# Summed adjacency stored by whole tiles of 128 destinations; the both-ways layer turns blocks of 128 by 128

## The diff under test

`sum_adj` is now one row block for each tile of 128 destinations, (T * P, T * P), with a tile's 128 destinations side by side. The first stage lays its sum out that way and writes it with one transfer for a tile in place of two; the missing second half of the last tile is set to zero. Layers 3 to 5 read four tiles of 128 columns for a group in place of eight batches of 64, and for the last group one tile (128 columns) in place of one batch (64). Layer 3 turns a block of 128 by 128 in one TensorE step instead of two of 128 by 64.

```diff
@@ -165,7 +165,7 @@
 
         edge_code = dram("edge_code", (E + KB, 1), I32)
         adj = dram("adj", (BATCHES * P, C * NB), HF)
-        sum_adj = dram("sum_adj", (BATCHES * P, T * NB), HF)
+        sum_adj = dram("sum_adj", (T * P, T * P), HF)
 
         table = dram("table", (T * P, RW), FP)
         sorted_rows = dram("sorted_rows", (T * P, RW), FP)
@@ -624,7 +624,7 @@
         hot_low = sb("hot_low_b", [P, 2, OH // RUN, P, RUN], HF)
         hot_code = sb("hot_code_b", [P, 2, OH // RUN, 2 * C, RUN], HF)
         batch = sb("batch", [P, 2, 2, C, NB], HF)
-        total = sb("total", [P, 2, 2, T, NB], HF)
+        total = sb("total", [P, 2, T, 2, NB], HF)
         sums = [sb(f"sums_b{i}", [P, P], FP) for i in range(2)]
         acc, h, h_t = sb("acc_b", [P, D], FP), sb("h_b", [P, 1, D], FP), sb("h_t_b", [P, P], FP)
         of_rel = batch[:, 1].rearrange("p h c n -> p (h c n)")[:, 0:R * T * KB].rearrange("p (r t k) -> p r t k", r=R, t=T)
@@ -727,11 +727,14 @@
                 def sum_relation(t, e, r):
 
                     n = halves(t)
-                    to = total[:, e, 0:n]
+                    to = total[:, e, :, 0:n].rearrange("p t h n -> p h t n")
                     of = lambda q: batch[:, e, 0:n, q * T:(q + 1) * T, :]
                     if r == 1:
                         wait(dve, evicted, units_before(t) + len(units(t)))
-                        wait(dve, total_out[e], (t - e) * 16)
+                        wait(dve, total_out[e], (t - e) * 8)
+                        if n == 1:
+                            dve.memset(total[:, e, :, 1], 0.0).then_inc(blanked, 1)
+                            dve.wait_ge(blanked, 5)
                         dve.tensor_tensor(to, of(0), of(1), ALU.add).then_inc(summed, 1)
                     else:
                         dve.wait_ge(summed, t * (R - 1) + (r - 1))
@@ -916,14 +919,14 @@
                                            batch[:, e, half].rearrange("p c n -> p (c n)")).then_inc(store[e], 16)
                     if has(t, 1):
                         wait_apart(sync, summed, t * (R - 1))
-                        for half in range(halves(t - 1)):
-                            sync.dma_start(sum_adj[bass.ds((t - 1) * (2 * P) + half * P, P), :],
-                                           total[:, 1 - e, half].rearrange("p t n -> p (t n)")).then_inc(total_out[1 - e], 16)
+                        sync.dma_start(sum_adj[bass.ds((t - 1) * P, P), :],
+                                       total[:, 1 - e].rearrange("p t h n -> p (t h n)")).then_inc(total_out[1 - e], 16)
 
                 passes(sync, one_pass)
-                for what in (store, total_out):
-                    sync.wait_ge(what[0], T // 2 * 32 + 16)
-                    sync.wait_ge(what[1], T // 2 * 32)
+                sync.wait_ge(store[0], T // 2 * 32 + 16)
+                sync.wait_ge(store[1], T // 2 * 32)
+                sync.wait_ge(total_out[0], (T // 2 + 1) * 16)
+                sync.wait_ge(total_out[1], T // 2 * 16)
 
 
 def overflow_edges(nc, m, number, rels, both_ways, scale, w):
@@ -1116,7 +1119,9 @@
     slots = 5 if rels == 5 else 4
     with stage(nc, f"l{number}_") as (sb, sem):
 
-        slot = [sb(f"slot{i}", [P, GB, HW * NB], HF) for i in range(slots)]
+        by_tile = rels == 1
+        COLS, WIDE = (4, P) if by_tile else (GB, NB)
+        slot = [sb(f"slot{i}", [P, COLS, HW * WIDE], HF) for i in range(slots)]
         sums = [sb(f"sums{i}", [P, GN], FP) for i in range(3)]
         acc = sb("acc", [P, 4, D], FP)
         hbuf = [sb(f"h{i}", [P, 4, D], FP) for i in range(2)]
@@ -1128,7 +1133,7 @@
         shift = sb("shift", [P, 4], FP)
         if both_ways:
 
-            column = [sb(f"column{i}", [P, 2 * HW, 4 * NB], HF) for i in range(COLUMNS)]
+            column = [sb(f"column{i}", [P, HW, 4 * P], HF) for i in range(COLUMNS)]
             column_in = [sem(f"column_in{i}") for i in range(COLUMNS)]
             column_turned, mixed = sem("column_turned"), sem("mixed")
             mix_bank = [psum[2][:, :].bitcast(HF), psum[5][:, :].bitcast(HF)]
@@ -1174,7 +1179,7 @@
 
         def size(g):
 
-            return (1, 1) if isinstance(g, int) and g == GROUPS - 1 else (GB, 4)
+            return (1, 1) if isinstance(g, int) and g == GROUPS - 1 else (COLS, 4)
 
         def bodies(eng, body):
 
@@ -1267,17 +1272,16 @@
                                 q = g * 2 + k
                                 if q >= COLUMNS:
                                     sync.wait_ge(column_turned, sum(x <= q - COLUMNS for x in halves_of_pairs(g)))
-                                b0, b1 = HALVES[k][0] * 2, min(HALVES[k][1] * 2, BATCHES)
-                                n_c = size(g)[1] * NB
-                                sync.dma_start(column[q % COLUMNS][:, 0:b1 - b0, 0:n_c],
-                                               stream.rearrange("(b p) c -> p b c", p=P)
-                                               [:, b0:b1, g * 4 * NB:g * 4 * NB + n_c]).then_inc(column_in[q % COLUMNS], 16)
+                                (t0, t1), n_c = HALVES[k], size(g)[1] * P
+                                sync.dma_start(column[q % COLUMNS][:, 0:t1 - t0, 0:n_c],
+                                               stream.rearrange("(t p) c -> p t c", p=P)
+                                               [:, t0:t1, g * 4 * P:g * 4 * P + n_c]).then_inc(column_in[q % COLUMNS], 16)
                             if is_past(here - slots + 1):
                                 wait_apart(sync, half_done, here - slots + 1)
                             a0, a1 = HALVES[k % 2]
                             of = stream.rearrange("(b p) c -> p b c", p=P)
-                            sync.dma_start(slot[hb % slots][:, 0:n, 0:(a1 - a0) * NB],
-                                           of[:, bass.ds(g * GB, n), (r * T + a0) * NB:(r * T + a1) * NB]) \
+                            sync.dma_start(slot[hb % slots][:, 0:n, 0:(a1 - a0) * WIDE],
+                                           of[:, bass.ds(g * COLS, n), (r * T + a0) * WIDE:(r * T + a1) * WIDE]) \
                                 .then_inc(arrived[hb % slots], 16)
                 bodies(sync, body)
 
@@ -1294,10 +1298,8 @@
                         pe.wait_ge(mixed, done - 1)
                     for t in range(a, end):
                         for c in range(n_c):
-                            for e in range(min(2, BATCHES - 2 * t)):
-                                out = mix_bank[done % 2][e * NB:e * NB + NB, ((t - a) * 4 + c) * P:((t - a) * 4 + c + 1) * P]
-                                one = pe.transpose(out, column[q % COLUMNS][:, 2 * (t - HALVES[k][0]) + e, c * NB:c * NB + NB],
-                                                   ident_h[:, :])
+                            out = mix_bank[done % 2][:, ((t - a) * 4 + c) * P:((t - a) * 4 + c + 1) * P]
+                            one = pe.transpose(out, column[q % COLUMNS][:, t - HALVES[k][0], c * P:c * P + P], ident_h[:, :])
                     one.then_inc(column_turned, 1)
 
                 def aggregate(i, seq, b, g):
@@ -1305,7 +1307,7 @@
                         for at in range(len(pairs)):
                             turn_column(0, at)
                     n, _ = size(g)
-                    bank = psum[BANK[b]][:, 0:n * NB].rearrange("p (b n) -> p b n", n=NB)
+                    bank = psum[BANK[b]][:, 0:n * WIDE].rearrange("p (b n) -> p b n", n=WIDE)
                     wait(pe, sums_copied, seq - BACK[b] + 1)
                     for k in range(halves):
                         hb = b * halves + k
@@ -1321,7 +1323,7 @@
                                 pe.wait_ge(mixed, g * len(pairs) + at + 1)
                             for part in range(2):
                                 one = pe.matmul(bank, now[:, a, part, :],
-                                                slot[hb % slots][:, 0:n, (a - a0) * NB:(a - a0 + 1) * NB],
+                                                slot[hb % slots][:, 0:n, (a - a0) * WIDE:(a - a0 + 1) * WIDE],
                                                 start=(k == 0 and a == 0 and part == 0),
                                                 stop=(k == halves - 1 and a == T - 1 and part == 1))
                         one.then_inc(half_done, 1)
@@ -1360,7 +1362,7 @@
                     n, k = size(g)
                     act.wait_ge(half_done, (seq + 1) * halves)
                     wait(act, w_done, seq - BACK[b] + 1)
-                    act.activation(sums[BANK[b]][:, 0:n * NB], psum[BANK[b]][:, 0:n * NB], ACT.Copy,
+                    act.activation(sums[BANK[b]][:, 0:n * WIDE], psum[BANK[b]][:, 0:n * WIDE], ACT.Copy,
                                    scale=m["unscales"][:, number:number + 1]) \
                         .then_inc(sums_copied, 1)
 
@@ -1398,10 +1400,9 @@
                             dve.wait_ge(arrived[half % slots], half // slots * 16 + 16)
                         dve.wait_ge(column_turned, done + 1)
                         for t in range(a, end):
```

(7 more changed lines are left out.)

## The program it belongs to

```
N, E, D, R = 3125, 100000, 128, 5
# block 1, three times: sums and counts by (dst, edge type)
seg = dst * R + edge_types
sums = segment_sum(h[src], seg, N * R).reshape(N, R, -1)
out = einsum('nrd,rde->ne', sums / maximum(cnt, 1), W) + h @ root + bias
# block 2: both ways
src_all, dst_all = concatenate([src, dst]), concatenate([dst, src])
nei_sum = segment_sum(h[src_all], dst_all, N)
out = h @ W_self.T + b_self + (nei_sum @ W_neig.T + b_neig)
# block 3, twice: mean over incoming edges
out = (segment_sum(h[src], dst, N) / maximum(deg, 1)[:, None]) @ W_l + b_l + h @ W_r
# block 4: a scan over the edges in order, with a gather of the sources
```

## Baseline

| what | value |
|---|---|
| median of 3 runs | 3137.97 us (3135.46 to 3139.58) |
| profiled execution, its own time | 3136.14 us |
| its span | 3134.3 us |
| TensorE matmul busy | 1667.3 us (53%) |
| VectorE busy | 2018.9 us (64%) |
| ScalarE busy | 846.8 us (27%) |
| GpSimd busy | 1035.3 us (33%) |
| granted TensorE clock, mean | 0.768 |

### Its profile

How to read it: one execution, slowest core, us unless ns; L and a number is a source line. 1 busy time by engine, 2 the same in 40 slices (tenths; PEclk the granted TensorE clock), 3 DMA queues, 4 the chain that set the end, 5 groups by cost and what they waited for, 6 DMA issues and landing times. The chain is left out here.

```text
span 3134.3 us, 49862 instructions
## 1 busy us (share of the span) xinstructions
PE 1667.3 (53%) x15126; PEld 1122.1 (36%) x15126; DVE 2018.9 (64%) x9315; ACT 846.8 (27%) x1810; POOL 1035.3 (33%) x1090
## 2 busy tenths in 40 slices
PE   1699999997999989999787880000000000000000
PEld 1499999993555545555443440000000000000000
DVE  7799999983444401112452332688888888888885
ACT  1377777760000001001001010222232322222231
POOL 6200000000000050000000056777777777777741
PEclk8799999998999999999887995555555555555555
DMA  4145455458888598884954573222222222222110
GB/s 111 56 196 236 197 211 228 188 225 300 276 272 276 185 307 292 273 272 151 338 177 149 176 238 89 55 55 54 55 54 55 54 55 54 55 54 55 51 36 14
DMA packets 271034, 483.97 MB, mean 154 GB/s; under 512 B 29120, under 2 KB 239934, under 8 KB 264454
## 3 DMA queue, kind: packets, MB, share of 16 engines
q1 hardware_dynamic: 232310, 409.22, 37.2%
q0 software_dynamic: 34624, 70.83, 8.7%
q10 hardware_dynamic: 3920, 2.03, 0.2%
HBM read 354.49 MB, written 127.54 MB: 154 GB/s over the span
## 5 line engine op out<-in xcount | busy, mean ns | idle before, releaser
L1323 PE MATMUL bank<-l_slot,parts 128*128 128x512 f16 (+1 forms) x4550 | 904.7, 357 | 41.9 <-DMA l_slot<-adj 23.1
L1676 POOL DMA_INDIRECT g_ring<-table,g_source x764 | 725.9, 950 | 261.5 <-issue 235.6
L1323 PEld LDWEIGHTS bank<-l_slot,parts 128*128 128x128 f16 x4550 | 400.1, 99 | 487.2 <-DMA l_slot<-adj 23.5
L818 ACT ACTIVATE b_batch<-bank 128x1000 f16<-128x1000 f32 (+1 forms) x400 | 393.6, 989 | 170.7 <-PE bank L857 165.3
L871 PE MATMUL bank<-b_batch,parts 128*128 128x128 f16 (+1 forms) x6250 | 402.5, 218 | 2.0 <-issue 2.0
L871 PEld LDWEIGHTS bank<-b_batch,parts 128*128 128x128 f16 x6250 | 373.0, 98 | 14.4 <-issue 2.1
L1738 ACT ACTIVATE parts<-g_ring,g_c 128x128 f32<-128x128 f32 x764 | 227.4, 386 | 410.5 <-DVE g_c L1896 410.5
L1430 DVE SCALAR_TENSOR_TENSOR l_acc<-bank,rcnt,l_acc 128x128 f32<-128x128 f32 x200 | 56.9, 344 | 425.0 <-PE bank L1334 425.0
L1486 POOL CAST place_i<-place 128x25 int32<-128x25 f32 x1 | 0.2, 205 | 980.2 <-POOLq L84 980.2
L1363 ACT ACTIVATE l_sums<-bank,unscales 128x512 f32<-128x512 f32 (+1 forms) x91 | 57.7, 634 | 948.5 <-PE bank L1323 948.5
L1912 DVE SCALAR_TENSOR_TENSOR bank<-bank,g_ab,parts 128x128 f32<-128x128 f32 x876 | 242.4, 351 | 55.3 <-ACT parts L1738 51.3
(11 more groups left out here) (297 smaller groups left out, 2109.2 us busy)
## 6 DMA issues: line engine op xcount, KB each, us to landing
l_slot<-adj SPq DMA_DIRECT2D x60, 1664.0 KB, 7.3
adj<-b_batch SPq DMA_DIRECT2D x49, 2000.0 KB, 9.7
l_slot<-adj SPq DMA_DIRECT2D x60, 1536.0 KB, 6.7
l_slot<-sum_adj SPq DMA_DIRECT2D x18, 1664.0 KB, 9.4
l_slot<-sum_adj SPq DMA_DIRECT2D x18, 1536.0 KB, 9.5
sum_adj<-b_total SPq DMA_DIRECT2D x49, 400.0 KB, 11.6
g_ring<-table,g_source POOLq DMA_INDIRECT x764, 2.5
l_column<-sum_adj SPq DMA_DIRECT2D x6, 1664.0 KB, 12.1
```

Of the source, the lines that this page charges most:

```text
L818: act.activation(batch[:, e, 0:n, :, at:at + 4], counts.rearrange("p n (h c) -> p h c n", h=n), ACT.Copy).then_inc(evicted, 1)
L1323: one = pe.matmul(bank, now[:, a, part, :], slot[hb % slots][:, 0:n, (a - a0) * NB:(a - a0 + 1) * NB], start=(k == 0 and a == 0 and part = ...
L1676: pool.indirect_dma_start(l.ring[:, k, t, :], None, table, bass.IndirectOffsetOnAxis(l.source[:, k, t:t + 1], 0)) \
```

## Measured

The edit saved 0.57% of the run time.

The changed kernel takes 3119.56 us (median of 6 runs, 3117.37 to 3123.73), beside 3137.34 us for the kernel before in the same comparison (6 runs): 17.8 us less, a ratio of 0.9943 with a 95% interval from 0.9932 to 0.9954. The prediction was 3132.5 us and the range began at 3122 us, so the time lies outside it. The profiled execution has a span of 3121.0 us and a mean granted clock of 0.769 (before 3134.3 us and 0.768). The two profiled executions differ by only 13.3 us. The changed one took 3123.16 us, 3.6 us above its median, and it comes to layer 3 3.5 us late: 0.3 us of that at the end of the first stage and 3.2 us in layers 1 and 2, which the change leaves alone.

The account below looks back on a forecast made before the run. The prediction took TensorE as the limit in the steady part of layer 3, which bounds the change. Its terms, 6 + 3.5 + 1.5 - 4.5 - 1 = 5.5 us less, gave 3132.5 us, between 3122 and 3141.

Parts of the forecast that it names:

- The turning in layer 3: Layer 3, TensorE: eight full-width steps at 60 ns replace sixteen half-width ones, 0.09 us less per pair, about 6 us less.
- 65 pairs: Layer 3, groups 1 to 5: the full pairs of source tiles said to save 0.09 us each, about 6 us.
- The start of layer 3: Start of layer 3: waits of 13.5 and 5.4 us for loads may shorten by 3.5 us with pieces twice as long.
- Layers 4 and 5: Layers 4 and 5: of 18.8 us waiting in two loads, 1.5 us may go.
- The last group, twice as wide: Layers 3 to 5, near a layer's end: 128 columns instead of 64 add 0.03 us per product, 4.5 us in all.
- The first stage: First stage: the last tile's blanking and its longer store may add 1 us.
- The stated rival: Layer 3 turning: full-width steps take 80 ns, 65 pairs lose 4.5 us, transfers give nothing: 3148 us; slower by over 0.2%: 0.11.
- side terms: Outside the turning: 3.5 and 1.5 us less from transfers, 4.5 us more from last groups, 1 us more in the first stage.
- hoped-for transfers: Loads in layers 3 to 5: 3.5 us less at layer 3's start and 1.5 us less in layers 4 and 5.
- feared costs: Wider last group in layers 3 to 5, 4.5 us more, and the first stage's blanking and longer store, 1 us more.

## Looking back

### Why the prediction was wrong

The change made the kernel 17.8 us faster (ratio 0.9943, 0.9932 to 0.9954); the forecast was 5.5 us. The direction and the place, the turning of blocks on TensorE between the products of layer 3, were right. The main cause is that TensorE no longer changes between half-width turning steps (64 columns of stationary data) and full-width products: that change cost 0.22 to 0.23 us for each pair of source tiles (eight blocks of 128 by 128 to turn, two in the last group), there and back, and 78 pairs had it. With the turning alone put back to half-width steps, on the new storage, the kernel took 3136.5 us, level with the 3138.3 us before, so by the medians the width of the turning is worth 17.0 us. With just one of a pair's eight blocks turned in two half-width steps it took 3137.5 us: the whole gain was gone for one step more.

**The turning in layer 3: said 6 us less, measured 17.9 us less for the layer (179.5 to 161.6 us), all of it from the width of the turning: on the new storage with half-width turning the layer took 179.5 us again.** This is the step that failed. The prediction took the 0.57 us from the first of sixteen half-width steps to the first product as the price of the steps, 36 ns each, guessed 60 ns for a full-width step, and got 0.09 us for a pair. Two things were wrong in it. First, 0.57 us held a fixed part: in the last group, where a pair took four such steps, they took 0.23 us, and the periods give 28 ns for a half-width step and 55 ns for a full one, so sixteen and eight take nearly the same time, 0.45 and 0.44 us. The lower number of steps is worth nothing here. Second, the stretch of the four products was taken as the products' own; it held another fixed part, at its end, and fell from 0.97 to 0.86 us although no product changed. Both could be read before: the row of the weight loads showed 0.42 us of idle time ahead of each half-width group and none ahead of the products, and the last group, with 4 steps in place of 16, had a period of 1.20 us beside 1.54 us. The Trainium skill, TensorEngine Tiling (Array Packing), section Key Properties, says that "Changing tiling mode (not just tile) drains the TensorE"; the runs here agree that such a change costs time, 0.23 us there and back: two of the eight blocks turned in halves side by side took 3139.2 us, two in halves with a full-width step between them 3154.1 us, though both kernels have ten steps for a pair.

**65 pairs: said; measured 78.** The 13 pairs of the last group, turned while the sixth is multiplied, save as much each (1.20 to 0.98 us) as the others, because the cost is one of passing and not of steps. 78 x 0.23 us is 17.9 us; that this meets the 17.8 us of the whole kernel so closely is in part luck. In the middle of the layer, between the first and the sixth copy of sums, the trace has 0.20 us for a pair on average, and at the start the clock gave 1.3 to 1.5 us of its own (below).

**The start of layer 3: said 3.5 us from the larger pieces of the loads, about half a microsecond found.** VectorE's first add of turned counts waited 13.5 us for its load before and 13.3 us after. A later wait of the same kind shrank from 5.4 to 3.3 us (to 4.4 us on the new storage with half-width turning). The start as a whole, from the first load to the first copied sums, shrank from 47.6 to 42.8 us, but with the new storage and half-width turning it was 47.1 us: only 0.5 us is the storage's. The loads do move bytes faster at that point (364 GB/s from 1518 to 1558 us before, 400 GB/s from 1520 to 1555 us after), but TensorE was busy for 39.4 of those 40 us before, so their rate was not what set the pace. Of the 4.3 us that go with the turning's width, 13 pairs at 0.23 us explain 3.0. The other 1.3 us are of the size that the clock explains: on the new storage with half-width turning the granted clock was 0.54 from 1520.1 to 1523.7 us, and there one pair with its products took 2.61 us in place of 1.54 and the next turning 0.99 in place of 0.57, 1.5 us together; the kernel before lost 1.6 us in the same way at a clock of 0.50, from 1518.1 us on. In the changed kernel the clock was 1.00 from its first product of the layer to the first copied sums. Whether the narrower turning makes this slow stretch, or only its place in time, one profile of each kernel does not show.

**Layers 4 and 5: said 1.5 us less waiting of TensorE for their first loads, measured 0.8 us** (18.8 to 18.0 us). This is no more than the scatter: the four other kernels with the new storage waited 17.8 to 20.2 us.

**The last group, twice as wide: said 4.5 us more in layers 3 to 5, measured 1.3 us.** The price of the work, 1.5 us a layer, was about right: in layer 4 the fifty products of the last group grew from 1.62 to 2.96 us. But only layer 4 paid it; there the copy of the last sums follows that of the sixth group by 5.02 us after and 3.68 us before. In layers 3 and 5 these two copies lie 6.98 and 6.50 us apart in both kernels: ScalarE's copy comes behind its part of the normalisation, and the longer products fit into that wait.

**The first stage: said 1 us more.** Layer 1's first load of counts is issued at 717.7 us, before at 717.4 us: 0.3 us. The four other kernels with the new storage issue it at 715.5 to 718.4 us, so no cost can be told from scatter.

**The stated rival, that full-width steps take 80 ns:** at a granted clock of 1.0 they take 55 ns, less than the 64 ns of the first layer's full-width products of 128 columns, a figure that includes time at a lower clock.

So the misses of the side terms nearly cancel (5 us of hoped-for transfers against 5.5 us of feared costs became 1.3 against 1.6, all of it near the scatter). The difference to the forecast, 12 us, is in the turning: 17.9 us in place of 6, of which about 16 us are the fixed cost of changing the width (13.1 us in the middle of the layer, 3.0 us at its start) and the rest is of the size of the slow stretch of the clock.

The same numbers in one table, median times, kernels in the order of passages per pair:

| turning in layer 3 | steps per pair | passages to half width per pair | period in the steady part | time |
|---|---|---|---|---|
| full width (the change) | 8 | 0 | 1.31 us | 3119.6 us |
| half width, old storage (before) | 16 | 1 | 1.54 us | 3137.3 and 3138.3 us |
| half width, new storage | 16 | 1 | 1.53 us | 3136.5 us |
| one block in halves | 9 | 1 | 1.54 us | 3137.5 us |
| two neighbouring blocks in halves | 10 | 1 | 1.54 us | 3139.2 us |
| two blocks in halves, one whole block between | 10 | 2 | 1.76 us | 3154.1 us |

### What to carry to other kernels

When half-width TensorE steps alternate with full ones, look at their shape before their number: here each passage between the two shapes cost a fixed 0.23 us, about half on the way in and half on the way out, and one block of eight in halves cost as much as all eight. Price a group of steps from two groups of different size, so that the slope gives the step and the rest gives the fixed part; a single stretch divided by its count hides the fixed part, and another part of it sits in the stretch of the neighbour. An idle time ahead of a weight load, in a stream that is otherwise back to back, was the sign here (0.42 us), and the releaser named beside it was not the cause.

### What the runs showed of the hardware

- Larger pieces in the `sum_adj` transfers (271034 packets in the kernel before, 227636 in the changed one) with the wider last group that goes with them gave no difference that can be measured: a ratio of 0.9994, 0.9985 to 1.0004, with the turning as before.
- Granted clock with nothing but turning steps on TensorE: in the kernel before, whose first product of layer 3 starts at 1519.07 us, it was 0.50 from 1502 to 1507 us, 0.92 from 1507.4 to 1510.4 us, 0.96 from 1512 to 1515 us and 0.50 again from 1515 to 1518 us. So the clock can rise to its full level while TensorE only turns blocks.
